# Attention's loop over sequences written out, and its row statistics moved into the next sequence

**Profile.** One profiled execution on the slowest core, in us unless ns is written; L12 is line 12 of the kernel. 1 busy time (PEld: TensorE's weight loads), 2 busy tenths in 40 slices (PEclk: granted clock), 3 DMA queues, 4 the chain that ended last, 5 costly groups with the idle time before them and its releaser, 6 DMA issues. The chain is left out here.

```text
span 2076.1 us, 44843 instructions
## 1 busy us (share of the span) xinstructions
PE 1905.8 (92%) x13345; PEld 1492.0 (72%) x13345; DVE 1753.4 (84%) x5201; ACT 1453.3 (70%) x3817; POOL 148.5 (7%) x132
## 2 busy tenths in 40 slices
PE   4989899999999999969998997999999999999699
PEld 3877777777777777758777775777677777777477
DVE  6867799999999989958776897989888898899797
ACT  3547377878777778745473875878777777787587
POOL 0013300000000000000030340000000000000033
PEclk9999999999999999989999898999999999999899
DMA  2002000000000000000022220000000000000032
GB/s 68 1 11 82 28 12 4 8 8 5 8 8 3 11 6 5 1 21 1 1 61 65 70 61 26 12 7 5 11 3 8 8 3 11 3 8 1 22 101 82
DMA packets 68900, 44.70 MB, mean 22 GB/s; under 512 B 9280, under 2 KB 61584, under 8 KB 68752
## 3 DMA queue, kind: packets, MB, share of 16 engines
q1 hardware_dynamic: 68752, 43.15, 7.3%
HBM read 32.56 MB, written 2.10 MB: 17 GB/s over the span
## 5 line engine op out<-in xcount | busy, mean ns | idle before, releaser
L523 ACT ACTIVATE a_prob<-a_prob,a_neg_max 128x512 f32<-128x512 f32 (+3 forms) x1024 | 571.6, 562 | 264.4 <-DVE a_neg_max L617 264.3
L617 DVE CUSTOM_DVE_ANT_0 a_prob<-bank,a_rel 128x512 f32<-128x512 f32 (+3 forms) x1024 | 430.4, 486 | 23.7 <-issue 23.6
L438 PE MATMUL bank<-ident,a_prob 128*128 128x128 f32 x2560 | 379.6, 280 | 18.9 <-DVE a_prob L646 10.2
L438 PEld LDWEIGHTS bank<-ident,a_prob 128*128 128x128 f32 x2560 | 295.3, 142 | 109.6 <-ACT a_pt L528 43.6
L646 DVE TENSOR_SCALAR a_prob<-a_prob,a_inv 128x512 f32<-128x512 f32 (+3 forms) x1024 | 314.8, 382 | 4.5
L455 PE MATMUL bank<-a_pt,a_v 128*64 128x512 f32 (+3 forms) x2048 | 303.9, 439 | 0.0
L455 PEld LDWEIGHTS bank<-a_pt,a_v 128*64 128x64 f32 x2048 | 135.8, 136 | 152.7 <-issue 119.1
L528 ACT COPY a_pt<-bank 128x512 f32<-128x512 f32 x384 | 218.3, 569 | 4.0 <-PE bank L438 4.0
L523 ACT ACTIVATION_READ_ACCUMULATOR a_prob<-a_prob,a_neg_max 128x1 f32 x1024 | 198.0, 193 | 0.0
L399 PE MATMUL bank<-a_k_pair,a_q_pair 64*128 64x512 f32 (+3 forms) x1024 | 182.8, 346 | 10.3 <-DVE a_k_pair L633 10.1
L624 DVE COPY a_pt<-bank 128x512 f32<-128x512 f32 x256 | 175.2, 684 | 14.3 <-PE bank L438 14.2
(11 more groups left out here) (301 smaller groups left out, 3747.7 us busy)
## 6 DMA issues: line engine op xcount, KB each, us to landing
t_w<-in_L_ffn_w SPq DMA_DIRECT2D x64, 256.0 KB, 3.6
early<-in_L_ffn_w SPq DMA_DIRECT2D x32, 256.0 KB, 3.0
a_xt_seq<-pair_hi SPq DMA_DIRECT2D x64, 64.0 KB, 1.8
a_xt_seq<-pair_lo SPq DMA_DIRECT2D x64, 64.0 KB, 1.9
x_tokens<-in_L_attn_x SPq DMA_DIRECT2D x4, 512.0 KB, 7.0
out<-x_tokens SPq DMA_DIRECT2D x8, 256.0 KB, 2.4
early<-in_L_attn_w_qkv SPq DMA_DIRECT2D x2, 512.0 KB, 4.6
a_wo<-in_L_attn_w_out SPq DMA_DIRECT2D x2, 512.0 KB, 4.5
```

The source lines that it names most:

```text
L438: ins = pe.transpose(turn_to[c][:, col:col + P], prob[:, ring, u, src:src + P], ident[:])
L523: nc.scalar.activation(tile, tile, ACT.Exp, bias=neg_max[:, ring, o:o + 1], scale=-1.0, accum_out=total[:, ring, o:o + 1]).then_inc(s_e, 1)
L617: nc.vector.tensor_tensor_reduce(out=prob[:, ring, u, at:at + size], in0=score_at(u, i), in1=rel[:, T - size:T], scale=-slope, scalar=-MAS ...
```

**Timings so far.**

| what | value |
|---|---|
| time, median of 3 | 2077.11 us (2072.77 to 2080.31) |
| the profiled execution: time; span | 2078.07 us; 2076.1 us |
| busy: PE; DVE; ACT | 1905.8 us (92%); 1753.4 us (84%); 1453.3 us (70%) |
| mean granted TensorE clock | 0.968 |
| instruction queues | 107 packets, 0.88 MB and 41 packets, 0.67 MB |

**Computes.**

```python
def _L0_attn_ref(x, w_qkv, w_out, b_out):      # 16 heads of 64
    q, k, v = jnp.split(x @ w_qkv, 3, axis=-1) # to heads, q * 64**-0.5
    sim = einsum('bhid,bhjd->bhij', q, k) + rel * slopes
    sim = where(causal, mask_value, sim)
    out = einsum('bhij,bhjd->bhid', softmax(sim), v)
    return out @ w_out + b_out
...
x = x + _L0_attn_ref(_layernorm(x), ...)
x = x + 0.5 * _L0_ffn_ref(_layernorm(x), ...)
x = x + 0.5 * _L1_ffn_ref(_layernorm(x), ...)
x = x + _L1_attn_ref(_layernorm(x), ...)
x = x + 0.5 * _L1_ffn_ref(_layernorm(x), ...)
```

**Modification.** The slots of the first seven sequences are written out, so that the sequence's number is a constant on every engine in both attentions. The statistics of a sequence move from behind its last output into the two slots that follow it (3 and 4 of the next sequence, the first two of what was a turn), two tiles in each, between a copy of the turned probabilities and the lower half of q. The statistics of the last sequence stay behind its last output. The DMA queue's own loop stays.

```diff
-        def slots(slot, loop):
+        def slots(slot):
...
-            with loop(0, B - 1) as b:
+            for b in range(B - 1):
                 for k in range(3, PAIRS + 3):
                     slot(b, k, "STVPAO")
...
-                slots(slot, pe.Fori)
+                slots(slot)
...
-                slots(slot, act.Fori)
+                slots(slot)
...
                     nc.vector.tensor_tensor(rows, rows, ys[1][:], ALU.add).then_inc(s_x, 1)
-                    if k % PAIRS == PAIRS - 1:
-
-                        dve.wait_ge(s_x, n + 1)
-                        for t in range(TT):
-                            tile = TT * at + t
-                            nc.vector.bn_stats(core.tile_stats[:, tile], x[:, tile]).then_inc(s_stat, 1)
+
+                def tile_stats(b, tiles):
+
+                    dve.wait_ge(s_x, PAIRS * (b + 1))
+                    for t in tiles:
+                        tile = TT * b + t
+                        nc.vector.bn_stats(core.tile_stats[:, tile], x[:, tile]).then_inc(s_stat, 1)
...
                         turn_copy(b, k - 1, 2)
+                    if b >= 1 and k in (3, 4):
+                        tile_stats(b - 1, (2 * k - 6, 2 * k - 5))
                     if "P" in work:
                         q_low(b, k + 1)
                     if "T" in work:
                         turn_copy(b, k - 1, 4)
                     if "O" in work:
                         add_output(b, k - 3)
+                    if b == B - 1 and k == PAIRS + 2:
+                        tile_stats(b, range(TT))
                     if "P" in work:
                         k_low(b, k + 1)
...
-                slots(slot, dve.Fori)
+                slots(slot)
```

**Effect.** New time over old: 0.974, so faster.

| | before | after |
|---|---|---|
| time, median | 2077.85 us (2072.77 to 2080.31, 4 runs) | 2022.88 us (2022.38 to 2024.33, 4 runs) |
| ratio | | 0.974, 95% interval 0.9721 to 0.9759 |
| span of the profiled execution | 2076.1 us | 2020.7 us |
| mean granted TensorE clock | 0.968 | 0.978 |

A forecast was written before the change was run, and what follows sets the result against it. The prediction took TensorE to set the pace where the change acts; 6 x 6.5 + 6 x 2.2 = 52 us, plus 2 us for the seventh sequences' statistics, made 54 us saved, so 2023 us, between 2013 and 2039.

The forecast's parts named there:

- TensorE sets the pace, and loses time only where one sequence meets the next: In the second attention, slots keep 9.76 us; TensorE stands only between turns of the loop, 13.2 us for the largest kind.
- The sum, 54 us: Both attentions: 52 us from six turns in each plus 2 us for the seventh sequence's statistics, 2.6% of the time.
- 39 us on six turns of the second attention: Second attention: each turn takes 84.6 us against 78.1 for eight slots at 9.76, 6.5 us too many, six times.
- 13 us on six of the first: First attention: each turn takes 80.3 us, 2.2 us too many, six times.
- 2 us on the statistics of the seventh sequences: Seventh sequence of each attention: moving its statistics wins 2 us in all; the last sequence's statistics stay.
- VectorE's 0.51, 1.01 and 2.99 us: VectorE at a turn's end, second attention: 0.51 us wait, 1.01 us statistics, 2.99 us idle for issue behind the branch.
- the statistics would cost nothing in their new place: Ahead of q's lower half: two statistics a slot, about 0.5 us, fit where VectorE idles 0.72 us for ScalarE.
- straight code not loaded in time (2149 us): Unrolled code: three stops of 2.99 us in each of 14 sequences cost 126 us, less 54 won; slower had chance 0.03.

**Why the prediction was right.**

The prediction was 2023 us (2013 to 2039), and 2022.88 us was measured.

**That TensorE sets the pace, and loses time only where one sequence meets the next: right.** It was read from slots 9.76 us apart in straight code and from TensorE waits that came once a sequence (the view covers five of the six branches). After the change all slots but those in which the pipeline fills or drains are 9.76 to 9.78 us apart, and TensorE's matmuls wait for nothing between 1390 and 1830 us. That a slower TensorE makes a longer slot shows in the kernel before: behind the branches of the second attention, slots with 6.8 us at half the clock took 15.3 to 15.5 us, those with 3.4 us 13.8 to 14.6 us.

**The main cause: VectorE came late at the end of every turn, and TensorE, the pacemaker, stood and then ran at its lower clock.** Two delays of VectorE added up. The larger was its own branch back to the loop's start: the slots behind a branch took 36.2 us over the pitch of 9.77 us, 30.0 of them in the second attention. With VectorE alone written out, the statistics moved, and TensorE and ScalarE left in loops, the kernel took 2021.93 us, as fast as the whole change. With VectorE alone in a loop, the statistics moved, it took 2036.95 us. The smaller delay was the statistics: their slots took 18.2 us over the pitch, and with everything written out but the statistics left in their old place the kernel took 2036.14 us, 13.3 us more than with them moved.

**The sum, 54 us: right, and each of its terms.** The prediction put 39 us on six turns of the second attention, 13 us on six of the first and 2 us on the statistics of the seventh sequences. The traces give 40.3 us for the second attention and 14.1 for the first, the seventh sequences' statistics among them, and the measured whole is 55 us. The sum held because it was taken from whole turns, so that it contained also what it did not name.

**What it did not name: the clock.** The prediction put the excess down to VectorE's 0.51, 1.01 and 2.99 us. In the second attention of before, TensorE stood 2.6 us behind a branch, and around its restart the granted clock fell from 1.00 to 0.50: the same matmul then took 0.63 in place of 0.39 us. This came behind each of the six branches, 31 us in all; after the change the clock stayed at 1.00 there. At half speed 31 us lose some 15 us of work, against the 30.0 us that the six slots took over the pitch. That is an upper estimate of the clock's part: 3.4 us more at 0.50, which is 1.7 us of work, made a slot 1.2 us longer.

**What it left unexplained: why a branch cost 5.0 us in the second attention and 1.0 in the first.** It is where VectorE's loop lies in the 8 KB blocks in which its instructions are loaded. With 64 idle instructions (semaphore increments that nothing waits for) put once ahead of VectorE's second loop, and nothing else changed in the kernel before, VectorE's stop fell from 2.99 to 0.74 us, the clock was 1.00, and the kernel took 2052.0 us in place of 2076.8. With 128 the stop was 3.04 us again, and it took 2084.2 us. So some 25 of the 55 us were won from an accident of placement that the change does away with, the lower clock included; the rest is about 1 us that each of the twelve branches cost even with the short stop, and the statistics. The trace before shows 30 instruction blocks loaded in 440 us, and 14 where VectorE alone is written out: its loop of eight slots was loaded again in each turn, and TensorE's and ScalarE's loops were not. The Trainium skill says, in "Runtime: NRT & Kernel Launch", section "Instruction fetch mechanics", that a taken branch whose target is not among the blocks held makes the engine wait for a load, while straight code is loaded ahead. The traces agree on both: stops of 0.7 to 3.3 us behind VectorE's branches, and no slot over 9.78 us in the sequences that were a loop. The long stop is two loads one behind the other: at the first branch of the second attention blocks were loaded at 1383.0 and 1385.4 us and VectorE went on at 1387.35, and with 64 instructions more one block at 1383.6 and VectorE went on at 1385.69. That the second load stops VectorE where too little of the first block lies behind the branch's target to cover it is argued from this, not shown.

**That the statistics would cost nothing in their new place: right.** Two of them take 0.47 us where VectorE had idled 0.72 us; 0.34 us are left.

**The way in which it could have become slower, straight code not loaded in time (2149 us): it did not happen.** TensorE, VectorE and ScalarE together loaded 50 blocks in 440 us of the second attention, and no wait is left there but those that come in every slot.

**What to carry to other kernels.**

Read the cost of a hardware loop from the slot behind the branch, engine by engine, and compare whole turns with straight code of the same kernel. It is the engine that is late to feed the pacemaker whose loop is worth writing out: here VectorE alone, with its statistics moved, gave the whole gain. Where a loop cannot be written out, try its place in the code, since 64 idle instructions were worth 25 us here; and put short side work, like statistics, where its engine waits for another anyway.

**What the runs showed of the hardware that was not expected.**

- VectorE's stop behind the same branch was 0.7 to 0.9 us or 3.0 to 3.2 us, by 64 instructions of placement, and 128 brought the long stop back (2.9 to 3.3 us). The short stop ended some 2 us behind the load of one 8 KB block, the long one some 2 us behind that of a second, 2.4 to 2.6 us after the first.
- A loop of eight slots was loaded anew in each turn on VectorE, in blocks of 8 KB, while TensorE's and ScalarE's loops showed no loads, and their branches cost nothing that could be seen.
- Four statistics took 1.01 us in a loop and 0.87 us in straight code. The 0.51 us ahead of them in the second attention were 0.15 us once the loop lay 64 instructions later, so that this wait too was probably in part one for instructions; no run shows that apart.
- Stops of 2.5 to 2.7 us at TensorE were each followed by a granted clock of 0.50 for 3.4 or 6.8 us; stops of up to 0.7 us in the first attention of before left it at 1.00.
